# LayerNorm's shift computed by GpSimd beside its scale, and other slots for the second stage's work

## The edit

A new helper, scale_and_shift, has GpSimd compute the power and then, behind a wait on its own semaphore, the product that is the shift; the mean is stored with its sign turned (times -0.5 in place of 0.5), so that a plain product serves. VectorE's ln_shift and ln_shift_a are gone, with all of their calls; this holds for both stages. The "shift" entries of the tables remain, but nothing reads them. In the first stage's steady part the slots stay as they are. Those of the setup, of the last batches of the first stage (LAST_AT), of the front of the second (the FRONT tables) and of the second stage are laid anew. Of the PSUM banks of the second stage the numbers are rotated by one; apart from that, two pieces change their bank (the third entry of z_bank and the fourth of up_bank), and the waits for banks follow.

```diff
 POOL1_AT = dict(scale0=-28, combine=(7, 36), residual=(39, 39, 42, 47), scale1=53)
 DVE1_AT = dict(moment=(-36, 47), shift=(-31, 50), split=(-22, 54), proj=(-18, -14, -13, -5, -4, -1), fold=(5, 27), spec0=(6, 10),
...
-PE_AT = dict(turn0=-27, in_=(-26, -25, -25, -24, -23, -23, -23, -22), conv=(-21, -21, -19, -17), step=(-14, -11, -7, -2), b=-9,
-             z=(10, 20, 27, 36), out=(38, 38, 38, 41), turn1=47, gate=(48, 50, 55, 55, 56, 56), up=(57, 59, 59, 61, 62, 62),
-             down=(63, 63, 63, 67))
-ACT_AT = dict(apply0=-27, turned0=-25, put_in=(-23, -22, -22, -22, -21, -21, -21, -19), put_conv=(-16, -16, -16, -14), silu=-12,
-              pre=(-10, -8, -3, 2), b=-5, exp=(-9, -6, -3, 3), log=(-7, -4, -1, 4), copy=(10, 17, 26, 35), apply1=47, turned1=49,
-              gate=(52, 53, 58, 58, 60, 60), silu_g=61, onep=(-9, -5, -2, 3))
-POOL_AT = dict(scale0=-29, fix=(-5, -3, 0, 7), du=(-2, -2, 9, 14), scale1=47, gate_y=(21, 28, 32, 40))
-DVE_AT = dict(moment0=-32, shift0=-30, pads=-25, delta=(-6, -3, 1, 10), skip=(11, 21, 30, 38), residual=(39, 40, 41, 43), moment1=44,
-              shift1=45, hidden=(61, 61, 62, 62, 63, 63), residual4=(66, 68, 69, 69), lost=(-9, -6, -2, 3), split=(-26, 49))
+PE_AT = dict(turn0=-28, in_=(-26, -25, -25, -24, -23, -23, -23, -22), conv=(-21, -21, -19, -17), step=(-14, -11, -7, -2), b=-9,
+             z=(10, 20, 28, 36), out=(38, 38, 38, 41), turn1=47, gate=(49, 50, 55, 55, 56, 56), up=(57, 59, 59, 60, 62, 62),
+             down=(63, 63, 64, 65))
+ACT_AT = dict(apply0=-26, turned0=-26, put_in=(-23, -22, -22, -22, -21, -21, -19, -19), put_conv=(-16, -16, -15, -12), silu=-12,
+              pre=(-9, -8, -2, 1), b=-5, exp=(-9, -6, -2, 2), log=(-7, -4, -1, 4), copy=(9, 19, 26, 33), apply1=46, turned1=50,
+              gate=(53, 53, 58, 58, 60, 60), silu_g=61, onep=(-9, -5, -1, 4))
+POOL_AT = dict(scale0=-26, fix=(-6, -3, 2, 7), du=(-2, -1, 11, 18), scale1=45, gate_y=(16, 24, 33, 40))
+DVE_AT = dict(moment0=-32, shift0=-28, pads=-24, delta=(-6, -3, 1, 8), skip=(13, 21, 30, 38), residual=(39, 40, 40, 43), moment1=43,
+              shift1=48, hidden=(61, 61, 62, 62, 63, 63), residual4=(66, 66, 68, 69), lost=(-9, -5, -2, 3), split=(-26, 50))
...
-            nc.vector.tensor_scalar(moments[:, :, 0:1], merged[:, :, 0:1], 0.5, None, ALU.mult).then_inc(done, 1)
+            nc.vector.tensor_scalar(moments[:, :, 0:1], merged[:, :, 0:1], -0.5, None, ALU.mult).then_inc(done, 1)
             dve.wait_ge(done, count + 4)
             nc.vector.scalar_tensor_tensor(moments[:, :, 1:2], merged[:, :, 1:2], 1.0 / D, merged[:, :, 3:4], ALU.mult, ALU.add).then_inc(done, 1)
 
-        def row_scale(moments):
-
-            return nc.gpsimd.tensor_tensor(moments[:, :, 2:3], moments[:, :, 1:2], neg_half[:].unsqueeze(2), ALU.pow)
+        def scale_and_shift(pool, moments, shift, scaled, shifted, count):
+
+            nc.gpsimd.tensor_tensor(moments[:, :, 2:3], moments[:, :, 1:2], neg_half[:].unsqueeze(2), ALU.pow).then_inc(scaled, 1)
+            pool.wait_ge(scaled, count + 1)
+            nc.gpsimd.tensor_tensor(shift, moments[:, :, 0:1], moments[:, :, 2:3], ALU.mult).then_inc(shifted, 1)
 
         def fold_residues(even, odd, even2, odd2, sums, done):
...
@@ -328,16 +330,16 @@
                 sweep(B, 0, B // 2, (2, 1))
                 sweep(B + 1, 1, B // 2, (2,))
 
-            down_bank = (0, 1, 2, 0)
-            out_bank = (1, 2, 0, 2)
-            in_bank = (1, 2, 0, 1, 0, 1, 2, 1)
-            conv_bank = (2, 0, 1, 1)
-            gate_bank = (2, 0, 1, 2, 1, 2)
-            step_bank = (1, 0, 1, 2)
-            up_bank = (0, 2, 0, 2, 0, 1)
-            z_bank = (0, 2, 1, 1)
-            turn_bank = ((2, 0), (2, 0))
-            b_bank = 0
+            down_bank = (1, 2, 0, 1)
+            out_bank = (2, 0, 1, 0)
+            in_bank = (2, 0, 1, 2, 1, 2, 0, 2)
+            conv_bank = (0, 1, 2, 2)
+            gate_bank = (0, 1, 2, 0, 2, 0)
+            step_bank = (2, 1, 2, 0)
+            up_bank = (1, 0, 1, 2, 1, 2)
+            z_bank = (1, 0, 0, 2)
+            turn_bank = ((0, 1), (0, 1))
+            b_bank = 1
 
             def pipeline_a(eng, part_a, setup_a, front):
...
@@ -803,13 +805,13 @@
                         else:
                             pe.wait_ge(gate_put, (b - 1) * KH + 1)
                     elif k == 2:
-                        if at(b, 15):
-                            pe.wait_ge(gate_put, 89)
-                        else:
-                            pe.wait_ge(abs_put, (b + 1) * KI + 3)
+                        if at(b, 0):
+                            pe.wait_ge(y_skipped, 2)
+                        else:
+                            pe.wait_ge(hid_ready, (b - 1) * KH + 2)
                     elif k == 3:
                         if at(b, 0):
-                            pe.wait_ge(y_skipped, 3)
+                            pe.wait_ge(abs_put, 7)
                         else:
                             pe.wait_ge(x4_ready, (b - 1) * TT + 2)
...
@@ -1038,14 +1038,16 @@
                     elif m == 2:
                         pe.wait_ge(hid_ready, b * KH + 1)
                     elif m == 3:
-                        pe.wait_ge(hid_ready, b * KH + 2)
+                        if at(b, 14):
+                            pe.wait_ge(gate_put, 89)
+                        elif at(b, 15):
+                            pe.wait_ge(gate_put, 95)
+                        else:
+                            pe.wait_ge(abs_put, (b + 2) * KI + 3)
                     elif m == 4:
                         pe.wait_ge(hid_ready, b * KH + 3)
                     elif m == 5:
-                        if at(b, 15):
-                            pe.wait_ge(gate_put, 95)
-                        else:
-                            pe.wait_ge(y_skipped, (b + 1) * KI + 3)
+                        pe.wait_ge(hid_ready, b * KH + 4)
                     for x_part, w_part in PASSES:
                         for k in range(KD):
...
                     elif t == 3:
@@ -1406,7 +1408,7 @@
 
                 def ln_scale_a(b, p, w):
                     pool.wait_ge(ln_moments_a[w], b * 6 + 6)
-                    row_scale(moments_a[p][:, w]).then_inc(ln_rstd_a[w], 1)
+                    scale_and_shift(pool, moments_a[p][:, w], shift_a[p][:, w], ln_rstd_a[w], ln_shifted_a[w], b)
 
                 def combine(b, s):
...
@@ -1704,11 +1699,6 @@
                         nc.vector.bn_stats(stats[:, w, t, :], x[:, t, :]).then_inc(ln_stats[w], 1)
                     dve.wait_ge(ln_stats[w], b * TT + TT)
                     merge_moments(dve, stats[:, w], merged[:, w], moments[:, w], ln_moments[w], b * 6)
-
-                def ln_shift(b, w):
-                    dve.wait_ge(ln_rstd[w], b + 1)
-                    nc.vector.scalar_tensor_tensor(shift[:, w], moments[:, w, :, 0:1], -1.0, moments[:, w, :, 2:3],
-                                                   ALU.mult, ALU.mult).then_inc(ln_shifted[w], 1)
 
                 def zero_pads(b):
```

More of the change, by code:

```diff
@@ L55 @@
                spec1=(29, 32), out=(16, 38), gate0=(23, 25), gate1=(46, 47), hidden=(57, 58, 61, 62, 67, 68), residual4=(83, 96))
[L56 to L69, removed]
@@ L76 @@
-POOL_AT = dict(scale0=-29, fix=(-5, -3, 0, 7), du=(-2, -2, 9, 14), scale1=47, gate_y=(21, 28, 32, 40))
-DVE_AT = dict(moment0=-32, shift0=-30, pads=-25, delta=(-6, -3, 1, 10), skip=(11, 21, 30, 38), residual=(39, 40, 41, 43), moment1=44,
-              shift1=45, hidden=(61, 61, 62, 62, 63, 63), residual4=(66, 68, 69, 69), lost=(-9, -6, -2, 3), split=(-26, 49))
+SETUP_PE = dict(filt=(-47, -25), ffn=(5, 7, 10, 12, 16, 16, 16, 18, 19, 20, 20))
+SETUP_ACT = dict(odd=(-44, -21), repeat=(-17, 19), wp=(-40, -37), ffn=(7, 8, 9, 10, 12, 13, 14, 17, 17, 20, 21), w_in=24)
@@ new lines @@
+SETUP_POOL = dict(taps=23)
+SETUP_DVE = dict(fold=(-35, -19), join=(-23, -10), wp=(-32, -32), scale=(2, 3, 14), ffn=(7, 8, 8, 9, 16, 16, 17, 18), w_in=37)
+LAST_AT = (0, 0, 0, 0, 0, 0, 0, 0, 0, 0, 3, 10, 15, 17, 19, 20, 20, 20, 22, 27, 30, 31, 31, 36, 37, 40, 44, 47, 48, 52, 52, 52,
+           54, 54, 56, 56, 57, 57, 57, 57, 58, 59, 60, 63, 67, 68, 70, 72, 74, 79, 80, 81, 82, 83, 85, 86, 87, 88, 89, 89, 90, 91,
+           92, 93, 94, 94, 94, 94, 94, 94, 94, 94, 94, 94, 94, 94, 94, 94, 94, 94, 94, 94, 94, 94, 94, 94, 94, 94, 94, 94, 94, 94,
+           94, 94, 94, 94)
@@ new lines @@
+FRONT_SP = dict(load=7, second=18, rows=95)
+FRONT_PE = dict(turn0=18, in_=(19, 27, 35, 38, 38, 43, 43, 43), conv=(43, 48, 49, 53), step=(56, 79, 82, 88), b=79)
+FRONT_ACT = dict(apply0=14, turned0=14, put_in=(22, 27, 35, 36, 37, 41, 44, 44), put_conv=(44, 44, 44, 47), silu=55, pre=(57, 74, 79),
+                 b=78, exp=(57, 78, 79), onep=(64, 78, 80), log=(78, 79, 80))
+FRONT_POOL = dict(scale0=47, fix=(71, 72), du=(76, 76))
+FRONT_DVE = dict(moment0=1, shift0=1, pads=18, split0=11, lost=(75, 76, 78), delta=(78, 82))
@@ L948, in steps @@
                             pe.wait_ge(conv_put, 1)
```

(18 more changed lines are left out.)

## What the kernel has to compute

```python
x = x + attn_a(layernorm(x))    # gated long convolution, done by DFT
x = x + ffn(layernorm(x))       # silu(gate) * up, 256 -> 768 -> 256
x = x + attn_b(layernorm(x))    # selective scan, 512 inner channels, 16 states
x = x + ffn(layernorm(x))

def layernorm(x):               # per row of 256
    return (x - mean(x)) / sqrt(var(x) + 1e-5)

def attn_b(x):
    xh, z = split(x @ W_in + b_in)
    xh = silu(short_conv(xh) + conv_b)
    B = (xh @ W_x + b_x)[..., 16:]
    delta = softplus(xh @ W_dt + b_dt)
    h_t = exp(delta_t * A) * h_(t-1) + delta_t * B_t * xh_t   # 512 x 16 states
    y = (sum over states of h) + xh * D
    return (y * silu(z)) @ W_out + b_out
```

## The kernel as it stood

| | |
|---|---|
| time, median of 3 | 3003.37 us (3002.7 to 3005.11) |
| the profiled execution | 3004.35 us, its span 3002.6 us |
| busy: TensorE matmul, VectorE | 2711.7 us (90%), 2403.5 us (80%) |
| busy: GpSimd, ScalarE | 1843.4 us (61%), 1534.0 us (51%) |
| mean granted clock of TensorE | 0.962 |

### One profiled run, no edit

One profiled execution on the slowest core, in us unless ns is written; L12 is line 12 of the kernel. 1 busy time (PEld: TensorE's weight loads), 2 busy tenths in 40 slices (PEclk: granted clock), 3 DMA queues, 4 the chain that ended last, 5 costly groups with the idle time before them and its releaser, 6 DMA issues. The chain is left out here.

```text
span 3002.6 us, 38407 instructions
## 1 busy us (share of the span) xinstructions
PE 2711.7 (90%) x13060; PEld 2073.9 (69%) x13060; DVE 2403.5 (80%) x2643; ACT 1534.0 (51%) x2392; POOL 1843.4 (61%) x984
## 2 busy tenths in 40 slices
PE   5899999999997976999999999999999999999978
PEld 4677787777776654676676776766766767667666
DVE  6888888888887179788788797887887978878892
ACT  3122212212221466757767667577576675775861
POOL 3333233333333078778788787887787877877890
PEclk8899999999999988999999999999999999999989
DMA  3000000000000111111021021010210210101100
GB/s 125 8 28 15 14 14 28 14 14 28 14 15 7 42 64 64 47 31 57 22 79 57 22 79 50 29 58 22 78 58 22 78 50 29 64 20 65 57 15 14
DMA packets 58240, 120.12 MB, mean 40 GB/s; under 512 B 8018, under 2 KB 35668, under 8 KB 58068
## 3 DMA queue, kind: packets, MB, share of 16 engines
q1 hardware_dynamic: 57268, 116.85, 11.2%
q10 hardware_dynamic: 800, 1.08, 0.1%
HBM read 100.62 MB, written 17.30 MB: 39 GB/s over the span
## 5 line engine op out<-in xcount | busy, mean ns | idle before, releaser
L1457 POOL TENSOR_TENSOR drive<-b_all,du 128x1024 f32<-128x1024 f32 x512 | 1236.7, 2430 | 292.2 <-DVE state L1698 281.2
L1698 DVE TENSOR_TENSOR_SCAN state<-pd,drive 128x1024 f32<-128x1024 f32 x512 | 1157.5, 2279 | 242.9 <-ACT pd L1248 99.3
L1248 ACT ACTIVATE pd<-delta,a_neg 128x511 f32<-128x511 f32 x1024 | 659.2, 681 | 254.3 <-DVE state L1698 254.1
L789 PE MATMUL py<-ident,state 128*128 128x128 f32 x4096 | 537.4, 282 | 116.4 <-DVE state L1698 87.5
L789 PEld LDWEIGHTS py<-ident,state 128*128 128x128 f32 x4096 | 481.6, 146 | 226.4 <-DVE state L1698 106.6
L1416 POOL TENSOR_TENSOR prod<-prod 128x512 f32<-128x512 f32 x128 | 236.1, 1869 | 477.9 <-DVE prod L1615 477.9
L956 PE MATMUL pm<-xh,w_dt 128*128 128x512 f32 x512 | 232.8, 599 | 26.7 <-ACT xh L1281 26.7
L1207 ACT COPY quarters_in<-pc 128x512 f32<-128x512 f32 x64 | 37.5, 585 | 411.7 <-PE pc L658 411.7
L926 PE MATMUL pm<-m_hidden,tap_diag 128*128 128x512 f32 x512 | 227.7, 592 | 0.0
L956 PEld LDWEIGHTS pm<-xh,w_dt 128*128 128x128 f32 x512 | 95.3, 191 | 129.5 <-issue 127.1
L1073 PE MATMUL pm<-wd,m_hidden 128*128 128x256 f32 x768 | 179.2, 393 | 1.1 <-DVE m_hidden L1742 1.1
(11 more groups left out here) (165 smaller groups left out, 4840.0 us busy)
## 6 DMA issues: line engine op xcount, KB each, us to landing
b_all<-b_mid SPq DMA_DIRECT2D x128, 512.0 KB, 6.0
x_in<-in_L_attn_a_x SPq DMA_DIRECT2D x16, 512.0 KB, 4.0
x_mid<-x_res SPq DMA_DIRECT2D x16, 512.0 KB, 2.9
x_front<-x_mid SPq DMA_DIRECT2D x16, 512.0 KB, 4.5
x_back<-x_mid SPq DMA_DIRECT2D x16, 512.0 KB, 4.2
out_x<-x_back SPq DMA_DIRECT2D x16, 512.0 KB, 3.2
tap_diag<-in_L_attn_a_filter_time ACTq DMA_DIRECT2D x1, 1024.0 KB, 6.7
hidden<-in_L_attn_b_W_in SPq DMA_DIRECT2D x1, 1024.0 KB, 4.8
```

Of the source, the lines that this page charges most:

```text
L789: mm = nc.tensor.matmul(ps_y[:, t * P:(t + 1) * P], state[u % STATES][:, j, t * P:(t + 1) * P], ident[:], start=(g == 0 and j == 0 and t = ...
L1248: e = nc.scalar.activation(decay[u % 2][:, j, 1:], delta[:, k, 1:], ACT.Exp, scale=a_neg[:, k, n:n + 1])
L1457: nc.gpsimd.tensor_tensor(drive[u % DRIVES][:], b_all[:, g * GN:(g + 1) * GN, :], du[:, k, :].unsqueeze(1).to_broadcast([P, GN, L]), ALU.m ...
L1698: nc.vector.tensor_tensor_scan(state[u % STATES][:].rearrange("p g n -> p (g n)"), decay[u % 2][:].rearrange("p g n -> p (g n)"), drive[u ...
```

## A guess before measuring

The prediction took TensorE, the second stage's busiest engine, and its idle time to set the pace: 3003 - 17 (shift) - 5 (copy of y) + 10 (other moves) = 2991 us, 8 times in 10 between 2965 and 3018 us.

## Timing with the edit

Change in run time: -1.3%.

The kernel after takes 2963.64 us (median of 4 runs, 2962.07 to 2965.18) against 3003.28 us: a ratio of 0.9867, 95% interval 0.985 to 0.9884, or 39.6 us less.

What follows compares the result with a forecast made beforehand.

Steps and rivals of the forecast that it cites:

- VectorE's shift was dear: Second stage: VectorE's 128x4 shift, usually 0.14 us, is held 2.23 us once a batch during GpSimd's drive; TensorE waits 2.76 us.
- Its size: Second stage: about 2.1 us of VectorE in each of 16 batches, 34 us in all; half, 17 us, credited.
- 5 us back for the copy of y: Second stage: TensorE's 11.3 us wait for the copy shrinks as the first copy moves from slot 10 to 9.
- 10 us lost for rows that come late to TensorE's first turn: TensorE's first turn one slot earlier, ScalarE's normalising one later: a microsecond or so of wait per batch, 10 us in all.
- The first stage: The product on GpSimd, as small as the shift, stays in the chain between scale and normalised rows: given nothing.
- The way to the other side: Second stage: late normalised rows lose two slots of slack; 2 us waited in each of 16 batches makes 3035 us; slower: 0.20.

## Afterwards

### Why the prediction was too small

**The main cause, and what it is worth.** The change is faster because of two things of nearly the same size: VectorE's shift is no longer held, some 2.1 us in a batch, by GpSimd's drive, and the new slots take waits of TensorE away. With the shift moved from VectorE to GpSimd and all slots left alone the kernel took 2975.13 us against 3003.74 us (28.6 us less); with the new slots and the shift left on VectorE it took 2980.06 us (23.7 us less); with both, and the first LayerNorm's scale left at its old slot, 2949.36 us (54.4 us less). The kernel as changed has that scale three slots later and takes 2963.64 us: that one move gives 14.3 us back.

**That VectorE's shift was dear: right, and shown.** The prediction read from one timeline that a shift of 128x4 takes 0.14 us in most calls and 2.23 us once in a batch, while GpSimd makes a drive. It is one of the two calls in a batch, in 13 of the 16 batches. The end of the held one that was read (2018.54 us) is the end of GpSimd's drive (2018.53 us), and with the same shift written as four instructions that read one tensor from SBUF, none was held and the kernel took 2982.15 us, 21.6 us less. The Trainium skill has this ("SBUF — State Buffer", Who interferes with whom): a VectorE instruction with two SBUF inputs contends with a GpSimd instruction that reads SBUF. The trace agrees: VectorE's scan, which has one input in PSUM, took 2254 to 2292 ns in all 512 calls, 393 of them beside a drive, and the small merges of the moments, with two inputs in SBUF, still take up to 2398 ns in the kernel after. Written for GpSimd the product takes 0.20 us and holds nothing.

**Its size was taken by half: this is the first step that failed.** The prediction put VectorE's held time at an estimated 34 us in all and credited half, 17 us, since TensorE was behind VectorE in most of the batch. The held time was 27.4 us, and with the shift alone moved the kernel took 28.6 us less, 2.18 us in each batch: it came back in full. Two things were missed. The scan behind the held shift was waited for directly, so what matters is this place and not the average over the batch. And the wait of 2.76 us had a second cost, in the windows of the same trace: for about 3 us behind it TensorE worked at a granted clock of 0.50. With the shift on GpSimd the wait is 0.73 us and the clock 1.00 there, and of the 2.18 us in a batch 1.01 us is idle time of TensorE and 1.17 us busy time: seen from TensorE, about half of the gain is work that no longer runs at the low clock. The low clock is not a condition for the gain, though: in the new slots the clock was at 1.00 with the shift on either engine, and moving it gave 30.7 us, nearly all of it idle time of TensorE (1.8 of 2.0 us in a batch).

**The new slots were taken as a small loss: the second step that failed.** The prediction had 5 us back for the copy of y that comes a slot earlier and 10 us lost for rows that come late to TensorE's first turn, and looked at no other slot. The turn's wait was sized well (12.1 us between 1300 and 2800 us in the kernel after, in pieces of 0.5 us at most), but the slots as a whole gave 23.7 us with the scale in its old place. In the trace of before, TensorE waited 21.2 us for the silu and 11.3 us for the copy of y in 1500 us, and neither wait is left. The silu's wait had been listed and no move was looked up for it: ScalarE's first gate copy goes from slot 52 to 53, and from ahead of the silu to behind it. The wait for the copy of y was given to the wrong copy: the prediction took the first of a batch, from slot 10 to 9, but the one that TensorE waited for is the fourth, from slot 35 to 33. How the 23.7 us divide among the moves is not shown.

**What a slot is worth can't be read from the wait in the other layout.** In the fastest kernel (both changes, with the scale at its old slot, 2949.36 us), taking back the four copies of y alone cost 58.6 us, and taking back the one gate copy cost 50.9 us, each about as much as all of the slots and the shift had gained together. The two go wrong in opposite ways. The gate copy stands too early in ScalarE's list and waits for TensorE with the silu and the decays behind it; TensorE then waited 2.32 us for the silu and VectorE 6.58 us for its next decay. The fourth copy of y stands too late, behind a decay that itself waits 4.74 us for VectorE, and TensorE waited 4.50 us for the copy. The clock fell to 0.50 behind both waits. Of the 4.29 us that a batch takes longer with the copies of y back, 3.23 us are idle time of TensorE and 1.05 us busy time; of the 3.71 us with the gate copy back, 2.13 and 1.58 us. Which of the many other moves bring gains, and what each of the four copies brings, was not tried.

**The late scale: not foreseen as a cost.** The prediction had the loss at TensorE's first turn. It came elsewhere: with scale and shift at GpSimd's slot -26, between two drives, the last gate product of y comes late, and the output projection waits 0.95 us for it in a batch. With the slot at -29 that wait is gone and the kernel is 14.3 us faster, 1.1 us in each batch, of which the visible wait is most.

**The first stage: right.** It was given nothing, and its batches take 58.0 us before and after. VectorE's shift was not held there in any call (147 to 165 ns).

**The way to the other side, 3035 us for normalised rows that come late, did not come,** although the pieces of that wait are there, 0.5 us at most each.

### What to carry to other kernels

Look for calls of one instruction that take far longer than its median, and at what ran on GpSimd until just the moment when they ended: a tiny VectorE instruction with two tensors from SBUF may cost as much as a large one, and one tensor and a scalar operand, or GpSimd itself, does the same work without being held. Price a wait of TensorE where it stands, with the granted clock of the few microseconds behind it in fine windows, and not by the mean busy share. When an engine works through a fixed list, ask of each moved piece what stands behind it in the list and what it stands behind; try a re-laid table piece by piece, since the piece that was not thought of (here the slot of the scale) may be giving back a quarter of the gain.

### What the runs showed that had not been expected

- The waits that brought the low clock were short: 2.76 us in the kernel before, 4.50 us and 2.32 us in the two kernels with one move taken back. Behind each of them windows at 0.50 follow for 2 us or more, with TensorE busy throughout. It did not follow every such wait: in one batch of the kernel with the gate copy taken back TensorE stood idle for the same 2.32 us (from 1832.1), and the windows from 1834 to 1840 are at 1.00. The wait of 1.62 us for the silu in the kernel before, in the same batch, had none of it: the windows around it are at 1.00.
- The shift was the smaller part of what VectorE loses in this way. Its other instructions with two tensors in SBUF (the merges of the moments and two products of the softplus) took 76 us more than their shortest times between 1300 and 2800 us of the kernel before, against 25 us for the shift, and 93 us more in the kernel after. All of those that were over by more than 0.3 us (61 before, 78 after) had been begun while a GpSimd instruction ran. What they cost in time was not tried.
- The engines hold each other both ways: GpSimd's drive, mostly 2.35 us, took 2.73 us when it was begun beside a VectorE instruction on two tensors in SBUF, of 0.67 us (both rows are of the kernel after).

```profile
1993.28 0.67 DVE L1713 SCALAR_TENSOR_TENSOR onep<-onep,expo 128x512 f32<-128x512 f32 x1
...
1993.44 2.73 POOL L1459 TENSOR_TENSOR drive<-b_all,du 128x1024 f32<-128x1024 f32 x1 [0.48 <-DVE state L1693]
```
